# Token attention: keys times normed rows, value and output weights multiplied once per layer

**Profiler page.** One profiled execution on the slowest core, in us unless ns is written; L12 is line 12 of the kernel. 1 busy time (PEld: TensorE's weight loads), 2 busy tenths in 40 slices (PEclk: granted clock), 3 DMA queues, 4 the chain that ended last, 5 costly groups with the idle time before them and its releaser, 6 DMA issues.

```text
span 663.8 us, 17416 instructions
## 1 busy us (share of the span) xinstructions
PE 612.4 (92%) x5097; PEld 423.8 (64%) x5098; DVE 396.7 (60%) x1428; ACT 386.3 (58%) x744; POOL 279.7 (42%) x328
## 2 busy tenths in 40 slices
PE   5989999998988999999999999989999999999970
PEld 5777786787663222222222224779999999999960
DVE  0447867985564156666666655756666666666650
ACT  0234538633447999999999997434444444444430
POOL 3222233333242135555565545614444354444451
PEclk9999999999987999999999999899999999999995
DMA  8999999910024645555555236689989999899935
GB/s 312 423 299 326 331 323 340 336 49 1 25 76 87 183 100 166 163 166 164 163 163 163 69 60 195 210 266 253 245 239 243 247 239 249 230 244 243 241 38 83
DMA packets 75555, 132.00 MB, mean 199 GB/s; under 512 B 34219, under 2 KB 60252, under 8 KB 74236
## 3 DMA queue, kind: packets, MB, share of 16 engines
q1 hardware_dynamic: 60156, 114.56, 55.3%
q0 software_dynamic: 11712, 14.19, 11.2%
q10 hardware_dynamic: 3648, 2.75, 1.4%
HBM read 105.53 MB, written 58.42 MB: 247 GB/s over the span
## 4 chain that ended last, share of the span: by engine, by line
PE 65%; DVE 10%; ACT 10%; issue 6%; POOL 3%; DMA 2%; SPq 1%; DVEq 1%; POOLq 0%; ACTq 0%
PE ps L1096 12%; PE ps L1124 9%; PE ps L957 8%; PE ps L1106 7%; ACT mid L1301 6%; PE ps L944 6%; ACT big L1301 3%; PE ps L759 3%; PE ps L768 2%; PE ps L789 2%; PE ps L799 2%; PE ps L796 2%; PE ps L883 1%; PE ps L865 1%; POOL rstd L556 1%
## 5 line engine op out<-in xcount | busy, mean ns | idle before, releaser
L1301 ACT ACTIVATE mid<-ps 128x1536 f32<-128x1536 f32 x108 | 153.6, 1473 | 6.1 <-PE ps L944 5.4
L1096 PE MATMUL ps<-big 128*128 128x128 f32 x756 | 99.1, 282 | 0.5 <-DVE big L1751 0.5
L1096 PEld LDWEIGHTS ps<-big 128*128 128x128 f32 x756 | 92.2, 194 | 4.2 <-issue 0.7
L700 POOL DMA_INDIRECT out<-big,mid x32 | 49.8, 1555 | 103.5 <-ACT mid L1346 98.4
L944 PE MATMUL ps<-mid 52*128 52x512 f16 x432 | 85.9, 385 | 6.5 <-ACT mid L1301 2.1
L1337 ACT ACTIVATE big<-big 128x384 f32<-128x384 f32 x63 | 33.0, 524 | 96.5 <-DVE big L1768 96.0
L957 PE MATMUL ps<-mid 128*32 128x384 f32 x864 | 85.9, 501 | 0.0
L1768 DVE TENSOR_SCALAR big<-ps,big 128x128 f32<-128x128 f32 x177 | 51.3, 346 | 36.1 <-issue 33.5
L1124 PE MATMUL ps<-big 128*128 x378 | 67.8, 328 | 0.9 <-issue 0.4
L1124 PEld LDWEIGHTS ps<-big 128*128 128x128 f32 x378 | 60.6, 190 | 2.1 <-issue 1.8
L944 PEld LDWEIGHTS ps<-mid 52*128 52x128 f16 x432 | 16.2, 94 | 68.1 <-ACT mid L1301 45.3
(11 more groups left out here) (285 smaller groups left out, 1077.5 us busy)
## 6 DMA issues: line engine op xcount, KB each, us to landing
big<-w_cat SPq DMA_DIRECT2D x63, 576.0 KB, 4.1
expert_in<-expert_in SPq DMA_DIRECT2D x16, 1774.5 KB, 45.9
big<-expert_in SPq DMA_DIRECT2D x63, 136.5 KB, 3.7
w_cat<-w_a SPq DMA_DIRECT2D x4, 1536.0 KB, 7.0
big<-w SPq DMA_DIRECT2D x2, 2304.0 KB, 8.2
big<-patches SPq DMA_DIRECT2D x8, 512.0 KB, 8.9
big<-patches SPq DMA_DIRECT2D x2, 2048.0 KB, 21.8
w_cat<-w_b SPq DMA_DIRECT2D x2, 1536.0 KB, 7.0
```

The lines of the kernel that those rows point to most:

```text
L700: nc.gpsimd.indirect_dma_start(sums[r], bass.IndirectOffsetOnAxis(ap=tok_idx[q], axis=0), yt[q], None, compute_op=ALU.add).then_inc(y_out[ ...
L1096: last = nc.tensor.matmul(banks[half][:, c * P:(c + 1) * P], w1_t[q][:, half * FF + c * P:half * FF + (c + 1) * P], xtT[r][:, 0:P], start= ...
L1301: nc.scalar.activation(probs[kb % 4], SETS[kb % 2], ACT.Exp, scale=0.5).then_inc(probs_ready, 1)
```

**Old kernel.**

- median of three runs: 664.87 us (661.8 to 666.82)
- profiled execution, its span: 665.59 us, 663.8 us
- TensorE busy over the span: 612.4 us (92%)
- VectorE busy over the span: 396.7 us (60%)
- ScalarE busy over the span: 386.3 us (58%)
- TensorE waits for VectorE's query subtraction (L1542), 0 to 200 us: 2.2 us in two waits
- ScalarE's copies of the values (L1234), 0 to 200 us: 9.5 us in 16

**Reference program.**

```python
x = einsum('bchpwq,dcpq->bhwd', patches, conv_w).reshape(b, 256, 128) + conv_b
for i in range(2):                                   # layers
    y = _ln(x, ln1_g[i], ln1_b[i])
    q, k, v = split(y @ qkv_w[i], 3, axis=-1)        # 8 heads of 64
    q = softmax(q, axis=-1) * 64 ** -0.5
    k = softmax(k, axis=-2)                          # over the 256 tokens
    ctx = einsum('bhnd,bhne->bhde', k, v)
    att = einsum('bhnd,bhde->bhne', q, ctx)
    x = x + att @ out_w[i] + out_b[i]
    hdn = gelu(_ln(x, ln2_g[i], ln2_b[i]) @ ff1_w[i] + ff1_b[i])
    x = x + hdn @ ff2_w[i] + ff2_b[i]
```

**Change tried.** The values are no longer computed for each image. With N the normed rows ahead of the layer norm's gain and bias, the key-value products become N^T k (K, two matmuls over all 512 columns, scaled by the gain as they leave PSUM), and W multiplies them by the product of value and output weights of each head. Those products are made once per layer: V0 transposes the value weights, V1 multiplies, VS sums the products and V2 turns that sum and the norm's bias into a term of the output bias. `FOLD` places these jobs in the list. The bias addition on GpSimd moves from T to W, the third image's first T behind the fourth convolution, and the out weights get a semaphore of their own.

```diff
+FOLD = [(("T", 0, 1), "V0", 0), (("conv", 0, 2), "V0", 1), (("A", 0, 1), "V1", 0), (("B", 0, 0), "VS", 0),
+        (("W", 0, 0), "V2", 0), (("C", 0, 0), "V1", 1), (("C", 0, 1), "VS", 1), (("K", 0, 3), "V2", 1)]
...
+    late = order.pop(order.index(("T", 0, 2, (6, 7))))
+    order.insert([job[:3] for job in order].index(("conv", 0, 3)) + 1, late)
+    for behind, stage, l in FOLD:
+        order.insert([job[:3] for job in order].index(behind) + 1, (stage, l, None, ()))
...
-ACC_JOBS = {"conv": 2, "A": 2, "B": 1, "K": 1, "C": 2, "D2": 2, "H": 2}
-ACT_JOBS = {"T": 1, "A": 2, "B": 1, "D1": 2, "PT": 1, "PP": 2, "PV": 1}
+ACC_JOBS = {"conv": 2, "A": 2, "B": 1, "K": 1, "V2": 1, "C": 2, "D2": 2, "H": 2}
+ACT_JOBS = {"T": 1, "V0": 1, "V1": 2, "B": 1, "D1": 2, "PT": 1, "PP": 2, "PV": 1}
...
+        wv_T = hid_flat[:, 0:LAYERS * INNER].rearrange("p (l c d) -> p l c d", l=LAYERS, c=NPAIR)
...
+        w_vo = [image_sb[l][:, 1, :].rearrange("p (i c d) -> p i c d", i=2, c=NPAIR) for l in range(LAYERS)]
...
-        ctx_bd = mid[:, 2048:4096].rearrange("p (b k d) -> p b k d", b=NB, k=NPAIR)
+        yk = mid[:, 2048:4096].rearrange("p (b n) -> p b n", b=NB)
...
-            nc.gpsimd.memset(mid[:, 2048:4096], 0.0).then_inc(consts_ready, 1)
...
+                attends = stage == "T" and l < LAYERS and before_attention[b]
                 if stage == "T" and l < LAYERS:
+                    before_attention[b] = not before_attention[b]
+                if stage == "T" and l < LAYERS and not attends or stage == "W":
                     pool.wait_ge(y_ready, t_norm[b])
-                    off = D * (1 + l) if before_attention[b] else D * (3 + l)
-                    before_attention[b] = not before_attention[b]
+                    off = D * (3 + l)
+                    if stage == "W":
+                        off = D * (1 + l)
+                        pool.wait_ge(acc_taken, folds[l])
...
-                        o = act_job()
-                        nc.tensor.matmul(o, yT[:, t * P:(t + 1) * P], qkvw_sb[:, l, 2 * INNER:3 * INNER],
-                                         start=True, stop=True).then_inc(act_ready, 1)
                         o = acc_job()
                         nc.tensor.matmul(o, yT[:, t * P:(t + 1) * P], qkvw_sb[:, l, 0:INNER],
                                          start=True, stop=True).then_inc(acc_ready, 1)
-                    v_job[b] = acts[0]
+                if stage == "V0":
+                    o = act_job()
+                    for c in range(NPAIR):
+                        last = nc.tensor.transpose(o[:, c * P:(c + 1) * P],
+                                                   qkvw_sb[:, l, 2 * INNER + c * P:2 * INNER + (c + 1) * P], ident[:])
+                    last.then_inc(act_ready, 1)
+                    fold_job[l] = acts[0]
+                if stage == "V1":
+                    pe.wait_ge(outw_in, 16)
+                    pe.wait_ge(act_taken, fold_job[l])
+                    halves_ = [act_job() for _ in range(2)]
+                    for c in range(NPAIR):
+                        for i, half in enumerate((0, HD)):
+                            last = nc.tensor.matmul(halves_[i][:, c * P:(c + 1) * P], wv_T[half:half + HD, l, c, :],
+                                                    outw_sb[half:half + HD, l, c, :], start=True, stop=True,
+                                                    tile_position=(half, 0))
+                            if c == NPAIR - 1:
+                                last.then_inc(act_ready, 1)
+                    fold_job[l] = acts[0]
+                if stage == "V2":
+                    pe.wait_ge(fold_ready, l + 1)
+                    nc.tensor.matmul(acc_job()[:, 0:D], beta_all[l], fold_sum[l], start=True, stop=True).then_inc(acc_ready, 1)
...
-                    pe.wait_ge(tokw_in, 16 * 4)
+                    pe.wait_ge(act_taken, fold_job[l])
                     pe.wait_ge(acc_taken, ctx_job[b])
                     pe.wait_ge(trk_taken, trks)
                     if ctxws:
                         pe.wait_ge(ctxw_taken, ctxws)
                     for h in range(NPAIR):
-                        last = nc.tensor.matmul(bank(7)[:, h * P:(h + 1) * P], ctx_bd[:, b, h, :], outw_sb[:, l, h, :],
-                                                start=True, stop=True)
+                        for i, half in enumerate((0, HD)):
+                            last = nc.tensor.matmul(bank(7)[half:half + HD, h * P:(h + 1) * P],
+                                                    yk[:, b, h * P + half:h * P + half + HD], w_vo[l][:, i, h, :],
+                                                    start=True, stop=True, tile_position=(0, half))
                     last.then_inc(ctxw_ready, 1)
                     ctxws += 1
                     ctxw_of[b] = ctxws
                 if stage == "K":
                     pe.wait_ge(trk_taken, keys_of[b][0])
-                    pe.wait_ge(act_taken, max(v_job[b], keys_of[b][1]))
+                    pe.wait_ge(act_taken, keys_of[b][1])
                     o = acc_job()
-                    for h in range(NPAIR):
-                        for s in range(2):
-                            for half in (0, HD):
-                                one = slice(h * P + half, h * P + half + HD)
-                                last = nc.tensor.matmul(o[half:half + HD, one], v_tok[2 * b + s][:, one],
-                                                        k_tok[:, 2 * b + s, one], start=(s == 0), stop=(s == 1),
-                                                        tile_position=(0, half))
+                    for s in range(2):
+                        last = nc.tensor.matmul(o, x_nrm[:, 2 * b + s, :], k_tok[:, 2 * b + s, :], start=(s == 0), stop=(s == 1))
...
-                        src = act_job()
-                        nc.scalar.activation(v_tok[2 * b + hp], src, ACT.Identity).then_inc(act_taken, 1)
                         act.wait_ge(kmax_ready, kts + 1)
                         for s in range(2):
                             h = 2 * hp + s
                         act.wait_ge(acc_taken, acc + s + 1)
                         nc.scalar.activation(q_tok[2 * b + s], q_tok[2 * b + s], ACT.Exp).then_inc(qexp_ready, 1)
+                if stage == "V0":
+                    src = act_job().rearrange("p (c d) -> p c d", c=NPAIR)
+                    nc.scalar.activation(wv_T[:, l, :, :], src, ACT.Identity).then_inc(act_taken, 1)
+                if stage == "V1":
+                    for i in range(2):
+                        src = act_job().rearrange("p (c d) -> p c d", c=NPAIR)
+                        nc.scalar.activation(w_vo[l][:, i, :, :], src, ACT.Identity).then_inc(act_taken, 1)
...
-            next_stage = dict(zip([job[:3] for job in schedule()], [job[0] for job in schedule()][1:]))
+            jobs = [job for job in schedule() if job[0] != "T" and job[0][0] != "V" or job[0] == "PV"]
+            next_stage = dict(zip([job[:3] for job in jobs], [job[0] for job in jobs][1:]))
...
+                if stage == "VS":
+                    dve.wait_ge(cols_in, 16)
+                    dve.wait_ge(act_taken, folded[l])
+                    products = image_sb[l][:, 1, :]
+                    for n in (4, 2, 1):
+                        step(nc.vector.tensor_tensor(fold_tmp[:, 0:n * D] if n > 1 else fold_sum[l], products[:, 0:n * D],
+                                                     products[:, n * D:2 * n * D], ALU.add))
+                        products = fold_tmp
+                    nc.vector.tensor_scalar(beta_all[l], ones[:], cols_sb[:, 2 + l:3 + l], None,
+                                            ALU.mult).then_inc(fold_ready, 1)
+                if stage == "V2":
+                    src = acc_job()[:, 0:D]
+                    out_bias = rows_sb[:, (1 + l) * D:(2 + l) * D]
+                    nc.vector.scalar_tensor_tensor(out_bias, src, HD ** -0.5, out_bias, ALU.mult, ALU.add).then_inc(acc_taken, 1)
...
-                    src = acc_job().rearrange("p (h n) -> p h n", h=NPAIR)
-                    nc.vector.tensor_copy(ctx_bd[0:HD, b, :, 0:HD], src[0:HD, :, 0:HD])
-                    nc.vector.tensor_copy(ctx_bd[HD:P, b, :, HD:P], src[HD:P, :, HD:P]).then_inc(acc_taken, 1)
+                    nc.vector.tensor_scalar(yk[:, b, :], acc_job(), cols_sb[:, l:l + 1], None, ALU.mult).then_inc(acc_taken, 1)
```

More of the change, by code:

```diff
@@ L131, in fusion_kernel @@
         k_tok = carve(NT_IMG * INNER).rearrange("p (t n) -> p t n", t=NT_IMG)
-        mlp_hid = carve(4 * NT_IMG * P).rearrange("p (h n) -> p h n", h=4)
+        hid_flat = carve(4 * NT_IMG * P)
+        mlp_hid = hid_flat.rearrange("p (h n) -> p h n", h=4)
+        wv_T = hid_flat[:, 0:LAYERS * INNER].rearrange("p (l c d) -> p l c d", l=LAYERS, c=NPAIR)
+        fold_sum, beta_all = [[hid_flat[:, LAYERS * INNER + (2 * i + l) * D:LAYERS * INNER + (2 * i + l + 1) * D]
+                               for l in range(LAYERS)] for i in range(2)]
```

(39 more changed lines are left out.)

**Forecast.** The prediction took TensorE and VectorE to limit the token stage in turn, both about full while images pass through A. Gains of about 3 us against costs of about 2.5 us gave 664.0 us, range 660.5 to 667.5 us.

**Outcome.** Run time went up by 1.6%.

The changed kernel takes 675.95 us (median of four runs, 673.47 to 679.74) against 665.16 us for the kernel before (median of four runs, too), a ratio of 1.0159 with a 95% interval of 1.0123 to 1.0195: slower by some 1.6%, outside the range. The profile after was taken in the fastest of its four executions, 673.47 us.

A forecast was written before the change was run, and what follows sets the result against it.

The forecast's parts named there:

- Removed TensorE work earns little beside a full VectorE: Token stage: TensorE's work falls by some 2 us, little reaches the end; in layer one A jobs wait for VectorE.
- 2.4 us of gain in layer two's A jobs: Layer two: first image gains 1.4 us, where the last subtraction ends behind the values' matmuls; other A jobs may give 1.
- The longer K and W lie in TensorE-bound stretches for a few images: about 1.5 us: Token stage: K 1.72 us for 1.08, W an estimated 1.2 for 0.89; cost about 1.5 us, for a few images.
- The products' price: Folded weights, made per layer: about 2 us each on TensorE, 4 in all; sums on VectorE an estimated 1.5 us each.
- The slower branch: VectorE's sums delay the next image's maxima, W's halves run in turn, 0.89 us more each: 672 us; slower by over 1%: 0.08.
- The sum: Whole launch: gains of about 3 us against costs of about 2.5 us, giving 664.0 us.

The follow-up runs named there:

- the change once more: The changed kernel itself, unaltered, run again beside the other experiments on one chip: 675.34 us, 1.0139 (1.0096 to 1.0183) to the kernel before.

**Why the prediction was wrong.**

**The main cause.** VectorE, not TensorE, paces layer one's attention, so the matmuls that the change removes there were free; what it adds is not. The once-per-layer products are the largest part of it: without them the changed kernel took 670.6 us, where the full change took 675.3 beside it and the kernel before 664.9, and layer two began 5.5 us earlier in the trace out of a delay of 8.4 (counted from layer one's first query subtraction). By the medians that is 4.8 us of 10.5, a little under half, and halving the work of K brought as much (670.0 us). But medians mix executions of different mean granted clock. At 0.976 to 0.977 the kernel without products took 666.9 to 667.7 us, the one with half of K 668.3 to 669.5, the full change 673.5 (one execution) and the kernel before 664.2 to 666.6. Within the products the largest piece is layer one's sums on VectorE. They take 1.76 us (1.47 and 0.29) in a stretch that VectorE fills, and they lengthen TensorE's gap ahead of the first K to 3.52 us, after which the granted clock is about 0.5 and K takes 3.45 us, not 1.95. With those sums alone placed ahead of the fourth convolution's additions, where VectorE waits, the kernel took 671.4 us, and layer two began 3.5 us earlier.

By the starts of like instructions the 8.4 us of the change's first profile arise as follows: 1.5 in the fourth convolution, 1.9 at the sums, 2.3 at the first image's K, 1.2 at the second's, and 1.5 from there to layer two.

**Removed TensorE work earns little beside a full VectorE: right, and stronger than forecast.** With the value matmuls and their copies alone taken out of the kernel before, it took 666.36 us against 666.48 (ratio 1.0017, interval 0.9996 to 1.0039). The forecast still counted 2.4 us of gain in layer two's A jobs, 1.4 of it in the first image; that term failed. In that kernel's trace layer two, from its first query subtraction to the last MLP addition, went from 76.8 to 76.1 us, a gain of 0.7, and layer one lost 1.1 with a fourth convolution of 8.91 us in place of 7.38.

**"The longer K and W lie in TensorE-bound stretches for a few images: about 1.5 us": the step that failed on K.** This was the forecast's price for the longer products of keys and rows (K) and of those with the output weights (W). The lengths were near: K 1.95 us against the 1.72 forecast, W 1.02 against 1.2. The place was wrong. The first image's K needs the PSUM bank that the query subtraction of another image's first tile frees, and VectorE then has only the second tile's maximum (0.68 us) and subtraction (0.69 us) to do before it reads K's result. In the kernel before the first K took 1.15 us and was hidden under them. The new one sticks out by 0.82 us at the full clock and by 2.31 at the low one; VectorE waited for K 4.9 us in five waits, and in the kernel before not at all. With K computed over one of its two token tiles that wait was 1.3 us and the kernel took 670.0 us.

**The products' price: sized about right on VectorE, left out of the sum on TensorE.** The sums were put at 1.5 us per layer and took 1.76. About 2 us per layer of TensorE's work were estimated and then counted only in TensorE's total, not among the costs. What that work costs isn't its length. The kernel without products began layer two 2.0 us ahead of the one that only had the sums earlier (76.4 and 78.4 us from layer one's first query subtraction). Of this 1.2 is there when VectorE reads the second image's K, 1.3 at the third's and 2.1 at the fourth's.

- The first step is the bias term's matmul. It takes the bank that the second image's K would have had, so K starts behind the second tile's query subtraction and not the first's (75.60 us, 0.14 behind it), and VectorE waits 1.34 us for it, where it waited 0.22 without the products. This is read from the list and the traces; the matmul wasn't moved by itself.
- The multiplication for layer two stands in the chain of waits with 1.09 us between C and W of layer one, but without it only 0.1 us more had been gained at the third K.
- The last 0.8 us arise where layer two's sums take 1.74 us of VectorE, between the reads of the third and the fourth K.

**The clock was not in the forecast.** Gaps were read as harmless because TensorE wasn't the limit. But the next job after a gap is one that VectorE waits for. In the change's first profile the fourth convolution ran 1.63 us longer behind a gap of 2.27 us, the first K 1.5 us longer behind 3.52; in its second only K was slow. With five matmuls whose results nobody reads put into those gaps, both ran at full speed and the kernel took 671.4 us, 4.3 us of TensorE work more and 4.6 us of time less. The Trainium skill, TensorE: Matmul & The Clock Gate, section "What's actually happening", says that the array stands at 1.2 GHz by default and that activity releases it to 2.4; the trace agrees, with 1.00 and 0.50 as the levels of the clock column and the low one behind the gaps.

**The slower branch came near by luck.** The forecast's way to the slower side gave 672 us. It had the sums delaying the next image's maxima, which happened, and W's halves running one after the other, 0.89 us more in each of eight, which didn't (1.02 us for 16 passes, where 8 took 0.89). So 7.1 of its 8 us never came; the clock, the waits for K and the rest of the products stand in their place.

**The sum.** As written, the gains were 2.4 us and 0.15 for each of eight K, 3.6 in all and not about 3, and the costs 1.5 and 1.5, 3.0 and not about 2.5. VectorE's one read of K took 0.75 us for two of 0.41, a saving of 0.08. Against the misses above these are small.

**What stays open.** The losses share parts: idle matmuls (671.4 us), earlier sums (671.4 us), both (669.9 us), half of K (670.0 us) and no products (670.6 us) can't be told apart by their medians. Without the products the stage still runs 4.2 us behind the kernel before at the last MLP addition. 1.6 of it is the slow convolution, and VectorE's four waits for K in that trace sum to 2.1 (0.82, 0.22, 0.82 and 0.22). The other 0.5 lies with W or the moved jobs and wasn't split; that the waits cost their whole length is argued. The moved bias addition and the third image's moved T were not tried by themselves.

**What to carry to other kernels.**

Before counting removed matmuls as time, look in each stretch at which engine has no gap: where another engine was as full, they were worth nothing here, and in some profiles the clock was low behind the gap they left. A price worked out for an added job has to stand in the sum, or a reason why not. Once-made work is cheap only where its engine waits; here VectorE waited 4.30 and 3.28 us for the fourth convolution, just ahead of the place where the sums were put. When a job gets longer, ask first who reads its result next and whether that engine has anything else to do. Where jobs take banks in turn, a job put in between changes which subtraction the next one waits for.

**What the runs showed of the hardware.**

The granted clock after a gap isn't settled by the gap alone. Behind the same 2.27 us the fourth convolution was slow in three profiles (9.01 us: the change, the sums earlier, half of K) and at full speed in one (7.38 us: the change once more). Behind 3.52 us the first K was slow in both profiles of the change (3.45 and 3.75 us), and behind 1.81 us it was not (1.96 us). In layer two the clock fell behind 1.85 us with the idle matmuls and with half of K, and behind the same 1.85 us it stayed at 1.00 with the sums earlier.

A K of four passes at the low clock took about 1.5 us more. In the kernel with the idle matmuls 1.6 us were lost in layer two, so a change of a microsecond or two in a stage like this is within what the clock moves between executions. Over the launch it shows too: of 26 executions of the kernel before, those at a mean granted clock of 0.977 took 664.0 to 666.7 us and those at 0.972 to 0.973 took 668.9 to 669.6.
